# Attention: GpSimd's second key multiply without its wait for the shift, and row transfers split around it

### Which function is being tuned?

```python
def softmax_kernel_features(data, proj, is_query):
    data_dash = einsum('bhnd,md->bhnm', data_normalizer * data, proj)
    diag_data = sum(square(data), -1) * 0.5 * data_normalizer ** 2
    stab = max(data_dash, -1) if is_query else max(data_dash)
    return ratio * (exp(data_dash - diag_data - stab) + EPS)

h = pooled(x) @ channel_weights
q, k, v = split(layernorm(h) @ W_qkv)
q1, k1 = features(q, True), features(k, False)
kv, ksum = einsum('bhnm,bhnd->bhmd', k1, v), sum(k1, 2)
out = einsum('bhnm,bhmd->bhnd', q1, kv) / einsum('bhnm,bhm->bhn', q1, ksum)
h = h + out @ W_proj + b_proj
# then h = h + sum of the two chosen experts of layernorm(h), weighted
```

### What does the change do?

The second multiply (t = 1) no longer waits for `sh_step`, the count of VectorE's shift steps; it waits for its factor alone. In the images with row transfers, half of the rows now follow the first multiply and half follow the second, where before all of them stood between the two. With two rows that is one and one, with four it is two and two.

```diff
                 def key_features(b, s, t):
 
                     pool.wait_ge(dk_done, 2 * b + t + 1)
-                    if t == 1:
-                        pool.wait_ge(sh_step, 6 * b + 6)
                     e = ek[:, s, t, :].rearrange("p (h m) -> p h m", m=M)
                     pool.tensor_tensor(e, e, dk[:, s, t, :].unsqueeze(2).to_broadcast([HT, NH, M]), ALU.mult)\
                         .then_inc(k1_done, 1)
@@
                     rows = (t1 - t0) // (b1 - b0)
                     pool.wait_ge(gate_d, GSTEPS * (g + 1))
                     for b in range(b0, b1):
-                        key_features(b + 1, (b + 1) % 2, 0)
-                        for j in range(rows):
-                            scatter(pool, t0 + rows * (b - b0) + j)
-                        key_features(b + 1, (b + 1) % 2, 1)
+                        for t in range(2):
+                            key_features(b + 1, (b + 1) % 2, t)
+                            for j in range(rows // 2 * t, rows // 2 * (t + 1)):
+                                scatter(pool, t0 + rows * (b - b0) + j)
```

### What did one profiled run look like?

One profiled execution on the slowest core, in us unless ns is written; L12 is line 12 of the kernel. 1 busy time (PEld: TensorE's weight loads), 2 busy tenths in 40 slices (PEclk: granted clock), 3 DMA queues, 4 the chain that ended last, 5 costly groups with the idle time before them and its releaser, 6 DMA issues. The chain is left out here.

```text
span 1925.9 us, 30314 instructions
## 1 busy us (share of the span) xinstructions
PE 1271.9 (66%) x8415; PEld 1030.9 (54%) x8415; DVE 1199.4 (62%) x2543; ACT 776.0 (40%) x1971; POOL 720.5 (37%) x724
## 2 busy tenths in 40 slices
PE   0204243245899969969986868109999999999500
PEld 0104131224477757757765646008888888888400
DVE  5774959583666676676666454416666666666266
ACT  2332342432366646646664535004444444444200
POOL 4000000000122236646665756244665665566400
PEclk9999999999999979989997878559999999999855
DMA  9996988970000001101111111334565555555298
GB/s 387 426 417 240 372 357 341 395 297 15 1 2 1 1 19 35 34 22 37 35 34 34 50 38 39 150 86 138 164 170 162 162 166 168 156 166 172 67 302 297
DMA packets 165048, 296.41 MB, mean 154 GB/s; under 512 B 52101, under 2 KB 137503, under 8 KB 154259
## 3 DMA queue, kind: packets, MB, share of 16 engines
q1 hardware_dynamic: 115596, 242.31, 35.9%
q0 software_dynamic: 23232, 42.59, 7.0%
q10 hardware_dynamic: 26183, 11.08, 2.1%
HBM read 236.79 MB, written 58.88 MB: 154 GB/s over the span
## 5 line engine op out<-in xcount | busy, mean ns | idle before, releaser
L858 DVE TENSOR_REDUCE h<-h 128x14 f32<-128x3584 f32 x63 | 244.1, 3880 | 62.6 <-DMA h<-in_x_dram 62.6
L451 POOL DMA_INDIRECT slots_d<-h,work x256 | 246.5, 963 | 73.2 <-issue 62.9
L1636 POOL DMA_INDIRECT y_d<-work x224 | 217.9, 973 | 99.2 <-issue 52.8
L622 POOL TENSOR_TENSOR work<-work 98x528 f32<-98x528 f32 x128 | 137.1, 1074 | 283.4 <-ACT work L772 196.0
L1501 PE MATMUL p_qt<-us,work 128*128 128x192 f32 x1344 | 233.3, 330 | 0.8 <-issue 0.8
L1501 PEld LDWEIGHTS p_qt<-us,work 128*128 128x128 f32 x1344 | 216.9, 190 | 9.8 <-ACT work L1525 7.9
L668 ACT ACTIVATE h<-h 128x256 f32<-128x256 f32 x294 | 117.5, 400 | 198.9 <-DVE h L858 111.6
L1561 DVE TENSOR_SCALAR work<-work 128x192 f32<-128x192 f32 x224 | 132.2, 651 | 60.5 <-DMA work<-slots_d 60.5
L1245 PE MATMUL p_qt<-kuw,work 128*98 128x104 f32 x1536 | 154.5, 258 | 1.1 <-ACT work L788 0.3
L1568 DVE TENSOR_TENSOR xtr<-p_kd,xtr 96x512 fp32r<-96x512 f32 x112 | 72.0, 682 | 129.8 <-ACT xtr L1534 129.8
L1245 PEld LDWEIGHTS p_qt<-kuw,work 128*98 128x98 f32 x1536 | 143.4, 167 | 8.6 <-ACT work L788 3.3
(11 more groups left out here) (233 smaller groups left out, 2871.8 us busy)
## 6 DMA issues: line engine op xcount, KB each, us to landing
h<-in_x_dram SPq DMA_DIRECT2D x84, 1792.0 KB, 12.5
us<-in_L_ffn_W_dram SPq DMA_DIRECT2D x112, 288.0 KB, 3.9
work<-slots_d SPq DMA_DIRECT2D x56, 400.0 KB, 3.5
work<-y_d SPq DMA_DIRECT2D x128, 147.0 KB
out_dram<-h ACTq DMA_DIRECT2D x32, 294.0 KB
slots_d<-us SPq DMA_DIRECT2D x16, 400.0 KB, 2.7
work<-in_L_ffn_b_dram SPq DMA_DIRECT2D x56, 96.0 KB
slots_d<-h,work POOLq DMA_INDIRECT x256, 2.4
```

The lines of the kernel that those rows point to most:

```text
L451: pool.indirect_dma_start(out=slots_d[:, :], out_offset=bass.IndirectOffsetOnAxis(ap=hbi[:, n, k:k + 1], axis=0), in_=h2v[:, n, :], in_off ...
L622: pool.tensor_tensor(e, e, dk[:, s, t, :].unsqueeze(2).to_broadcast([HT, NH, M]), ALU.mult)\
L858: dve.tensor_reduce(strips[:, r % RING, s, :], xt[:, s, :].rearrange("p (k j l) -> p j k l", k=PATCH, l=PATCH), AX.XY, ALU.add).then_inc(p ...
L1636: pool.indirect_dma_start(out=y_d[:, :], out_offset=bass.IndirectOffsetOnAxis(ap=ydst[:, s, q:q + 1], axis=0), in_=ys[:, s, q, :], in_offs ...
```

### What were the times without the change?

| | us |
|---|---|
| time, median of 3 runs (lowest, highest) | 1922.16 (1920.03, 1924.22) |
| the profiled execution's own time | 1927.68 |
| its span in the profile | 1925.9 |
| GpSimd's multiplies `L622`, 128 in all | 137.1 busy, 1074 ns each |
| GpSimd's indirect transfers `L451`, 256 in all | 246.5 busy, 963 ns each |
| images with two rows, 925 to 1018 us: TensorE, VectorE, GpSimd busy of 93.0 | 78.35, 62.40, 54.11 |
| images with four rows, 1027 to 1126 us: the same of 99.0 | 82.90, 47.83, 77.94 |
| waits of GpSimd's first multiply for its factor in that stretch, after the first image | 0.28, 0.38, 1.31 |

### Did it help?

Change in run time: +1.3%.

The kernel after takes 1948.37 us (median of 4 runs, 1947.23 to 1952.06) where the kernel before takes 1923.19 us beside it: a ratio of 1.0126, 95% interval 1.0111 to 1.0141, slower. The spans of the two profiled executions differ by 20.7 us (1946.6 against 1925.9) and the medians by 25.2 us; the profiled execution of before was itself 4.5 us above its median (1927.68 against 1923.19), which is the difference.

What follows compares the result with a forecast made beforehand. Bounds: the loop of TensorE, ScalarE and VectorE (about 9.2 us) without transfers or with two rows, GpSimd with four. Sum 1922 + 38 - 12 = 1948 us; predicted 1946 us, range 1922 to 1963 us.

Steps and rivals of the forecast that it cites:

- Earlier keys buy nothing where GpSimd has slack: Images without transfers or with two rows: the 9.2 us loop bounds, so the second multiply's earlier result buys nothing.
- The multiply will lie on the shift and hold one of its steps: Second multiply, 1.07 us, runs over VectorE's shift and may hold a step through SBUF; elsewhere 1526 ns against median 370.
- 0.4 to 0.7 us in 18 images and 0.8 to 1.05 us in 32, 38 us in all: Later shift end per image, without transfers (18) and with two rows (32): 10 + 28 = 38 us lost.
- 12 us won in the two groups with four rows: Second multiply no longer behind four transfers, 5 us at each group end, plus about 2 us of first-multiply waits.
- The strongest other side: Small shift operations aren't held by the multiply, only the 12 us gain remains: 1910 us; faster given 0.15.

### Why was the prediction right?

The kernel got 1.3% slower (1923.2 to 1948.4 us) because VectorE's first shift step, 0.18 us of work, now stands still until GpSimd's second key multiply, which it shares the time with, is done: 1.11 us for the step where two rows are sent, 0.68 us where none are. The step lies on the loop that sets the period. With the wait for the shift put back, and the rows still split, the kernel took 1914.1 us beside 1924.1 us for the kernel before, and the step 183 ns again in those images. Point by point:

- *Earlier keys buy nothing where GpSimd has slack.* Right. The steady period without rows and with two was 9.22 us before and in no variant shorter.
- *The multiply will lie on the shift and hold one of its steps, as another GpSimd multiply held a VectorE operation in the experts' stage (1526 ns beside a median of 370).* Right, and shown by dose: a multiply over half of the heads, 0.63 us in place of 1.07, cut the step from 1.11 to 0.67 us and the period from 10.10 to 9.65 us. The Trainium skill has the rule ("SBUF — State Buffer", section "Who interferes with whom"): a VectorE instruction with two SBUF inputs contends with a GpSimd instruction that reads SBUF, and a cast can contend too when its operands meet the conditions of a mode that uses both ports. The runs agree, as far as they show it (not the mode of the cast): with one of the step's inputs moved to PSUM it took 0.18 us beside the running multiply, and the cast behind it took 0.89 us; the kernel took 1935.8 us so.
- *0.4 to 0.7 us in 18 images and 0.8 to 1.05 us in 32, 38 us in all.* The price of one meeting was right, the sum somewhat large. Measured: +5.7 us over the first 18 images (the steady period went from 9.22 to 9.62 us, the low end of that range), +26.1 us over 30 periods with two rows (0.87 us each), and +1.3 us in the two periods between these images that have a gate computation in them, 33.1 us in all. The step is held 0.93 us longer than before, and TensorE's wait took over 0.89 us of it: there was hardly any slack in front of the shift.
- *12 us won in the two groups with four rows: 5 us once in each, as the second multiply no longer stands behind four transfers, and 2 us of waits of the first multiply.* Right. The two groups, each with the gate passage ahead of it, took 7.9 and 3.9 us less, 11.8 us in all, and 11.6 us less with the wait put back, so this gain belongs to the split of the rows. In the first group the last multiply needn't wait for four transfers (5 us), and the 2.0 us for which the first multiply used to wait for its factor are gone. TensorE's granted clock rose there from 0.81 to 0.95 as well, but the period is GpSimd's own work (12.13 us).
- *The strongest other side: no hold, 1910 us.* It did not come, but it was well priced: with the wait put back, and with it no hold in the images without rows or with two, the kernel took 1914.1 us beside 1924.1, 10 us won.

The sum of the prediction was 1948 us, the forecast 1946 us, without a word on the 2 us between them. That it lies 2 us from the measured 1948.4 us is in part luck: by the traces the loss was 33 us and not 38, but the traces add up to 21.3 us where the medians differ by 25.2 us, and the stage of the missing 4 us isn't known. The reason that the prediction was right is that both prices were in rows of the trace before: the exclusion in another stage of the same kernel, and the time at which each instruction would come.

What the prediction didn't look at is the first multiply, and the traces show two cases of it. In the images without rows or with two it does not meet the shift; of the VectorE instructions beside it, the maximum of the queries, read from PSUM, takes 0.70 us with the multiply and without it. In images with four rows, once the rows are split, it does meet the shift: the first step takes up to 1.70 us there, with the wait put back too, and yet the steady period of the first such group is 12.12 to 12.14 us in both kernels: eight transfers and two multiplies of GpSimd.

What was not tried: a shift in which no step has two inputs in SBUF and none is a cast from SBUF to SBUF, to see whether the multiply then holds nothing.

### What carries over to other kernels?

A wait that seems to order nothing can keep two engines from meeting: before taking one away, lay the freed instruction on the timeline at its new start and see what of VectorE lies on it there with its operands in SBUF. Look in the same trace for a long maximum beside a short median (370 and 1526 ns here): it gives the price of such a meeting for nothing. And take the two halves of an edit apart: here splitting the transfers was worth 10 us (1924.1 to 1914.1 us) and removing the wait on top of it cost some 34 us (to 1948.4 us), while the wait removed without the split cost 11 us (1935.2 us).

### What did the runs show of the hardware?

- The hold can begin before the multiply does in the profile. With the wait removed alone, after a gate, a subtraction of 0.18 us on VectorE began at 875.10 us while GpSimd was still at the indirect transfer ahead of the multiply (874.64 to 875.60); the multiply ran from 875.62 to 876.70, and the subtraction ended at 876.75, 1.65 us long. The kernel after shows the same in images with four rows:

```profile
1120.24 0.96 POOL L451 DMA_INDIRECT slots_d<-h,work  x1 [0.30 <-issue]
1120.65 1.70 DVE L986 SCALAR_TENSOR_TENSOR shf<-ss,qm 98x24 f32<-98x24 f32 x1
1121.21 1.09 POOL L620 TENSOR_TENSOR work<-work 98x528 f32<-98x528 f32 x1
```

So being first on the timeline by 0.5 us didn't let it through. The Trainium skill says in the same section ("SBUF — State Buffer", "Who interferes with whom") that "Issue order, not op shape, decides who blocks"; by the starts that the profile gives, these rows don't agree. The profile does not show when GpSimd's claim began.
- Transfers that another transfer follows hold such a step only briefly: with the wait removed alone, the first step lay between or beside indirect transfers in 31 images and took 182 to 228 ns.
- A GpSimd multiply over half of the elements took 0.63 us against 1.07 us. An estimate from these two: about 0.2 us of it does not depend on the size (2 x 0.63 - 1.07 = 0.19).
